# Places of edges in the order of sources: from bucket scans in the first layer to group-wise placing in the scatter pass

## The edit

Each placing now handles one group of 16 tiles for all 49 buckets at once: a mask of bucket x tile, row counts, a TensorE sum that gives the base of each row, a scan, and a sum over buckets. Groups 0 and 1 are placed in the first layer (beats 5 and 6), groups 2 to 48 in groups 0 to 23 of the scatter pass, two in each. The indices of the transfers are worked out by VectorE, group by group; GpSimd did it before for all of them at once. `posn` is turned and stored for the residual tiles at group 26 instead of 9.

```diff
+def count_rows(m, v, link, hit, bank, rowc, g):
+    n_s = [P, BLOCKS, G]
+    link(v.tensor_tensor(buckets_of(hit), m.blk[:, G * g:G * (g + 1)].unsqueeze(1).to_broadcast(n_s),
+                         bank[:, B_IOTA:B_IOTA + BLOCKS].unsqueeze(2).to_broadcast(n_s), ALU.is_equal))
+    return v.tensor_reduce(rowc, buckets_of(hit), AX.X, ALU.add)
+
+def base_of_rows(nc, m, bank, rowc):
+    base = bank[:, B_BASE:B_BASE + BLOCKS]
+    nc.tensor.matmul(base, m.above[:, :], rowc, start=True, stop=False)
+    return nc.tensor.matmul(base, m.const[:, C_ONE:C_ONE + P], m.run[:, :], start=False, stop=True)
+
+def place_rows(m, v, link, hit, upto, bank, rowc, ahead, g):
+    base, zero = bank[:, B_BASE:B_BASE + BLOCKS], bank[:, B_ZERO:B_ZERO + 1]
+    v.tensor_tensor(m.run[:, :], m.run[:, :], rowc, ALU.add)
+    link(v.tensor_tensor_scan(upto, hit, zero.to_broadcast([P, TILES]), 0.0, ALU.add, ALU.add))
+    link(v.tensor_tensor_scan(ahead, rowc, zero.to_broadcast([P, BLOCKS]), 0.0, ALU.add, ALU.add))
+    link(v.tensor_tensor(ahead, ahead, rowc, ALU.subtract))
+    link(v.scalar_tensor_tensor(base, base, -1.0, ahead, ALU.add, ALU.subtract))
+    for lo, hi in BUCKET_PARTS:                       # (0, 25), (25, 49)
+        here, place = buckets_of(upto)[:, lo:hi, :], buckets_of(bank[:, 0:(hi - lo) * G])
+        link(v.tensor_tensor(place, here, base[:, lo:hi].unsqueeze(2).to_broadcast([P, hi - lo, G]), ALU.add))
+        link(v.tensor_tensor(here, buckets_of(hit)[:, lo:hi, :], place, ALU.mult))
+    link(v.tensor_reduce(m.posn[:, G * g:G * (g + 1)], upto.rearrange("p (n s) -> p s n", s=G), AX.X, ALU.add))
...
 # phase_attend, VectorE
-                def rank_scan(n, half):
-                    base = so_far[:, :] if half else base_p[:, n:n + 1]
-                    link(v.tensor_tensor_scan(rank_bank, hit[:, n % 2, half * HALF:(half + 1) * HALF], zero_bank.to_broadcast([P, HALF]), base, ALU.add, ALU.add))
-                def rank_keep(n, half):
...
-                    link(v.copy_predicated(m.posn[:, here], hit[:, n % 2, here], rank_bank))
+                def first_places(g):
...
+                    count_rows(m, v, link, hit[:, :], bank[6], rowc[:, :], g).then_inc(places_ready, 1)
+                    dve.wait_ge(places_psum, 4 + g)
+                    place_rows(m, v, link, hit[:, :], trow[:, :], bank[6], rowc[:, :], ahead[:, :], g)
...
                     elif b.x == TABLES:
                         bucket_tables(1)
-                        for n in range(RANKED_EARLY):
-                            rank_bucket(n)
+                    elif b.x in PLACED_AT:
+                        first_places(PLACED_AT.index(b.x))
...
 # the calls of rank_scan, rank_keep and rank_bucket in each beat are gone
 # phase_scatter, GpSimd
-                link(p.tensor_tensor(aside[:, 0:TILES], aside[:, 0:TILES], m.posn[:, :], ALU.subtract))
-                link(p.tensor_tensor(away[:, :], away[:, :], aside[:, 0:TILES], ALU.mult))
-                link(p.tensor_tensor(away[:, :], away[:, :], m.posn[:, :], ALU.add))
-                link(p.tensor_copy(idx[:, :], away[:, :]))
-                link(p.tensor_tensor(aside[:, G:G + RES], aside[:, G:G + RES], m.posn[:, G:G + RES], ALU.add))
...
+                    if g < GROUPS:
+                        pool.wait_ge(idx_ready, g + 1)
 # phase_scatter, VectorE
+                def indices(link, g):
+                    here = slice(G * g, G * (g + 1))
+                    dve.wait_ge(put_link, PUT_LINKS)
+                    link(v.tensor_tensor(to_aside[:, :], aside[:, here], m.posn[:, here], ALU.subtract))
+                    link(v.tensor_tensor(to_aside[:, :], to_aside[:, :], away[:, here], ALU.mult))
+                    v.tensor_tensor(idx[:, here], to_aside[:, :], m.posn[:, here], ALU.add).then_inc(idx_ready, 1)
+                def place(g):
+                    if g < GROUPS:
+                        dve.wait_ge(rows_based, g - 1)
+                        place_rows(m, v, link, hit[:, :], upto[:, :], by_rows, rowc[:, :], ahead[:, :], g)
+                        indices(link, g)
...
                     v.tensor_tensor(OT[:, k, :, :], dstR[:, k, :, :], ...).then_inc(OT_ready, 1)
+                    if g < PLACED:
+                        count(2 * g + 2)
                     for q in range(QUADS):
...
                         v.tensor_tensor(cross[:, k, ...], ...).then_inc(back_ready, 1)
+                        if g < PLACED and q == 1:
+                            place(2 * g + 2)
+                            count(2 * g + 3)
+                    if g < PLACED:
+                        place(2 * g + 3)
 # phase_scatter, TensorE
+                        if g < PLACED and q % 2 == 1 and 2 * g + 2 + q // 2 < GROUPS:
+                            pe.wait_ge(rows_counted, 2 * g + 1 + q // 2)
+                            base_of_rows(nc, m, by_rows, rowc[:, :]).then_inc(rows_based, 1)
```

More of the change, by code:

```diff
@@ L175, in windows, with buckets_of @@
                                skip_runtime_bounds_check_because="each field is a block of nodes") for u in range(QUAD)]
+B_BASE, B_IOTA, B_ZERO = 400, 449, 511
+BUCKET_PARTS = [(0, 25), (25, BLOCKS)]
+def buckets_of(hit):
+    return hit.rearrange("p (n s) -> p n s", s=G)
+def count_rows(m, v, link, hit, bank, rowc, g):
[19 more added lines that the diff above has]
+    link(v.tensor_reduce(m.posn[:, G * g:G * (g + 1)], upto.rearrange("p (n s) -> p s n", s=G), AX.X, ALU.add))
 def pairs(engine, groups, emit):
@@ L414, in phase_nodes @@
         x_in = [sem(f"x_in{k}") for k in range(len(X_PARTS))]
[L415 to L419, removed]
+        chain, pe_w, pe_i, pe_t = (sem(n) for n in ("n_chain", "pe_w", "pe_i", "pe_tables"))
+        waug_ready, xt_psum, xt_ready, h_psum, h_ready = (
+            sem(n) for n in ("waug_ready", "xt_psum", "xt_ready", "h_psum", "h_ready"))
+        amask_ready, ff_ready, tables_ready, idx_done = (
+            sem(n) for n in ("amask_ready", "ff_ready", "tables_ready", "idx_done"))
         C = m.const
@@ L514, in _ @@
                 link(v.tensor_scalar(block_i[:, :], first_i[:, :], 7, None, ALU.arith_shift_right))
-                v.tensor_copy(first_f[:, :], first_i[:, :]).then_inc(first_ready, 1)
+                v.tensor_copy(first_f[:, :], first_i[:, :]).then_inc(tables_ready, 1)
                 node_rows(3)
@@ L520, in _ @@
                 node_rows(4)
-                dve.wait_ge(pe_f, 1)
+                dve.wait_ge(pe_t, 1)
                 half = TILES // 2
@@ L526, in _ @@
                     link(last)
-                v.tensor_tensor(cnt[:, 2:3], cnt[:, 0:1], cnt[:, 1:2], ALU.add).then_inc(cnt_ready, 1)
+                v.tensor_tensor(cnt[:, 2:3], cnt[:, 0:1], cnt[:, 1:2], ALU.add).then_inc(tables_ready, 1)
                 node_rows(5)
-                dve.wait_ge(pe_c, 1)
+                dve.wait_ge(pe_t, 2)
                 link(v.tensor_copy(crow[0:1, 0, :], bank[6][0:1, 0:RES]))
@@ L539, in _ @@
                 v.scalar_tensor_tensor(base[0:1, TILES:STEPS], crow[0:1, 3, :], float(P), crow[0:1, 2, :],
-                                       ALU.mult, ALU.add).then_inc(base_ready, 1)
+                                       ALU.mult, ALU.add).then_inc(tables_ready, 1)
                 node_rows(6)
@@ L546, in _ @@
                 v.tensor_copy(m.wtab[:, :], word_f[:, :])
-                dve.wait_ge(pe_b, 1)
+                dve.wait_ge(pe_t, 3)
                 for w in range(2):
@@ L608, in _ @@
                 pe.wait_ge(idx_done, 2)
-                pe.wait_ge(first_ready, 1)
+                pe.wait_ge(tables_ready, 1)
                 for w in range(2):
@@ L612, in _ @@
                                             first_f[0:1, w * TILES // 2:(w + 1) * TILES // 2], start=True, stop=True)
-                last.then_inc(pe_f, 1)
+                last.then_inc(pe_t, 1)
                 project(4)
                 project(5)
-                pe.wait_ge(cnt_ready, 1)
-                nc.tensor.matmul(bank[6][0:1, 0:RES], cnt[:, 2:3], C[0:RES, C_ID:C_ID + RES], start=True, stop=True).then_inc(pe_c, 1)
+                pe.wait_ge(tables_ready, 2)
+                nc.tensor.matmul(bank[6][0:1, 0:RES], cnt[:, 2:3], C[0:RES, C_ID:C_ID + RES], start=True, stop=True).then_inc(pe_t, 1)
                 project(6)
-                pe.wait_ge(base_ready, 1)
+                pe.wait_ge(tables_ready, 3)
                 for w in range(2):
@@ L622, in _ @@
                                             base[0:1, w * STEPS // 2:(w + 1) * STEPS // 2], start=True, stop=True)
-                last.then_inc(pe_b, 1)
+                last.then_inc(pe_t, 1)
 def phase_attend(nc, m):
@@ L669, in phase_attend @@
             sem(n) for n in ("turned", "filled", "meta_out", "s_chain", "p_chain", "o_chain", "border_ready", "factor_ready"))
[L670 to L673, removed]
+        blk, hit = m.blk, sb("hit", [P, TILES], I32)
+        trow = sb("trow", [P, TILES])
+        cntp, cumx = sb("cntp", [P, BLOCKS]), m.run
```

(101 more changed lines are left out.)

## What the kernel has to compute

```
# layer 0: attention
h = (x @ W_node.T).reshape(n, 8, 16)
score = leaky_relu(s_src[src] + s_dst[dst] + s_edge)
w = softmax of score over the edges of each dst
x = layernorm(x + elu(segment_sum(h[src] * w, dst)))
# layer 1: both directions
out  = segment_sum(x[src] * e, dst)
out += segment_sum(x[dst] * e, src)
x = layernorm(x + out)
```

## The kernel as it stood

| | before |
|---|---|
| time, median of 3 (lowest to highest) | 3427.51 us (3424.42 to 3432.09) |
| the profiled execution: its own time, its span | 3432.16 us, 3430.4 us |
| PE busy | 1810.0 us (53%) |
| DVE busy | 1952.2 us (57%) |
| ACT busy | 1330.9 us (39%) |
| POOL busy | 2360.7 us (69%) |
| mean granted TensorE clock | 0.697 |

### One profiled run, no edit

One profiled execution on the slowest core, in us unless ns is written; L12 is line 12 of the kernel. 1 busy time (PEld: TensorE's weight loads), 2 busy tenths in 40 slices (PEclk: granted clock), 3 DMA queues, 4 the chain that ended last, 5 costly groups with the idle time before them and its releaser, 6 DMA issues. The chain is left out here.

```text
span 3430.4 us, 54925 instructions
## 1 busy us (share of the span) xinstructions
PE 1810.0 (53%) x9969; PEld 1671.6 (49%) x9969; DVE 1952.2 (57%) x4934; ACT 1330.9 (39%) x3873; POOL 2360.7 (69%) x2463
## 2 busy tenths in 40 slices
PE   3277777777777734343333333320556555656553
PEld 3276776776677733233233223320455555555553
DVE  6877767777767684222222222220777776777677
ACT  1154444444444631000000000000677777777662
POOL 2777777777767315777777777777577777777771
PEclk8577667677767866665665665665787877777776
DMA  4333333333333136475566655652766666566551
GB/s 117 63 72 74 70 70 70 66 72 68 69 66 64 39 88 180 142 197 161 158 161 170 162 158 161 175 127 60 200 184 182 169 169 179 163 172 170 163 144 49
DMA packets 685049, 430.91 MB, mean 126 GB/s; under 512 B 185620, under 2 KB 643630, under 8 KB 684718
## 3 DMA queue, kind: packets, MB, share of 16 engines
q1 hardware_dynamic: 603666, 255.15, 30.5%
q0 software_dynamic: 78336, 170.81, 18.2%
q10 hardware_dynamic: 2716, 1.37, 0.1%
HBM read 349.12 MB, written 77.99 MB: 125 GB/s over the span
## 5 line engine op out<-in xcount | busy, mean ns | idle before, releaser
L1588 POOL DMA_INDIRECT rows_by_src<-cross,idx_s x784 | 750.8, 958 | 293.3 <-issue 287.8
L798 POOL DMA_INDIRECT ring<-h_rows,src_idx x784 | 756.1, 964 | 272.8 <-issue 234.2
L1475 POOL DMA_INDIRECT share<-x_rows,src_idx x784 | 739.8, 944 | 263.4 <-issue 223.1
L1729 PE MATMUL bank<-acc_odd,OT_s 128*128 x1664 | 358.8, 389 | 695.1 <-DVE OT_s L1699 548.0
L1729 PEld LDWEIGHTS bank<-acc_odd,OT_s 128*128 128x128 f32 x1664 | 319.8, 273 | 734.6 <-issue 721.3
L1926 DVE TENSOR_TENSOR acc<-acc,bank 128x128 f32 x1664 | 464.9, 287 | 203.7 <-issue 118.9
L2000 PE MATMUL bank<-share,O_c 128*128 128x128 f32 x1568 | 307.1, 357 | 474.0 <-DVE share L1970 465.7
L1704 DVE TENSOR_TENSOR cross<-ea_s,bank 128x512 f32<-128x512 f32 x208 | 143.1, 688 | 722.1 <-DMA rows_by_src<-cross,idx_s 652.3
L2000 PEld LDWEIGHTS bank<-share,O_c 128*128 128x128 f32 x1568 | 266.5, 256 | 509.8 <-DVE share L1970 411.1
L1611 ACT COPY cross<-srcT 128x4 f32<-128x4 f32 x196 | 38.0, 197 | 912.1 <-DMA rows_by_src<-cross,idx_s 912.1
L1262 PE MATMUL bank<-ring,O_b 128*128 128x136 f32 x1664 | 341.3, 363 | 94.0 <-DVE ring L1155 85.3
(11 more groups left out here) (301 smaller groups left out, 2574.0 us busy)
## 6 DMA issues: line engine op xcount, KB each, us to landing
srow<-rows_by_src SPq DMA_DIRECT2D x98, 576.0 KB
dstR<-in_dst SPq DMA_DIRECT2D x98, 512.0 KB, 9.4
ea_s<-in_ea SPq DMA_DIRECT2D x98, 512.0 KB, 11.9
ea_c<-in_ea SPq DMA_DIRECT2D x98, 512.0 KB
ring<-h_rows,src_idx POOLq DMA_INDIRECT x784
rows_by_src<-cross,idx_s POOLq DMA_INDIRECT x784, 4.1
share<-x_rows,src_idx POOLq DMA_INDIRECT x784
ef<-in_ea SPq DMA_DIRECT2D x49, 128.0 KB
```

Of the source, the lines that this page charges most:

```text
L798: nc.gpsimd.indirect_dma_start(ring[:, x % RING, s, :], None, m.H, bass.IndirectOffsetOnAxis(ap=at, axis=0)).then_inc(rows_in[x % RING], 16)
L1475: nc.gpsimd.indirect_dma_start(m.got_rows[:, k, s, :], None, m.X1, at).then_inc(m.got[2 * QUADS + QUADS * k + q], 16)
L1588: p.indirect_dma_start(m.S, bass.IndirectOffsetOnAxis(ap=at, axis=0), cross[:, k, s, :], None).then_inc(put[k][q], 16)
L1729: last = nc.tensor.matmul(bank[q][:, u * P:(u + 1) * P], OT[:, k, QUAD * q + u, :], m.x1[:, bass.ds(blocks[u], 1), :].rearrange("p b f -> ...
```

## On the chip

Run time went up by 1.8%.

| | before | after |
|---|---|---|
| time, median (lowest to highest) | 3429.8 us (3424.42 to 3433.97), 4 runs | 3490.88 us (3486.91 to 3497.65), 4 runs |
| ratio, 95% interval | | 1.0181 (1.0157 to 1.0205) |
| span of the profiled execution | 3430.4 us | 3485.1 us |
| first transfer of the scatter pass starts | 1306.7 us | 1240.9 us |
| last transfer of the scatter pass starts | 2355.9 us | 2407.6 us |

The change makes the kernel slower by 1.8%. By "the pass" I mean from here on the stretch from the first to the last indirect transfer of the scatter pass. The three stretches of the two spans say where: -65.8 us before the first transfer of the scatter pass, +117.5 us inside the pass, +3.0 us behind it; the sum is +54.7 us, the difference of the spans.

What follows compares the result with a forecast made beforehand. GpSimd was taken to bound the first layer, and VectorE to become the scatter pass's limit. The terms 3427.5 - 60 + 70 + 2 gave 3439 us; it predicted 3438 us, 8 in 10 between 3388 and 3486.

Steps and rivals of the forecast that it cites:

- The first layer gives back 60 us, 35 to 75: First layer: scans leaving VectorE return ring waits and part of the drain, less two early placings; 60 us, 35 to 75.
- The indices moved into the node phase add 2 us: Node phase: working out transfer indices there adds about 2 us to the kernel.
- One placing costs 8.7 us: Scatter pass: one placing takes VectorE 8.7 us, including 0.3 us of chain waits.
- 22.4 were forecast: Scatter pass: VectorE needs 5.0 + 17.4 = 22.4 us a group, before short waits for TensorE.
- With short waits for TensorE about 23.1 us: Scatter pass: with short waits for TensorE, VectorE needs about 23.1 us a group, against GpSimd's 20.2.
- The sum, +70 us in the pass: Scatter pass: VectorE's excess over GpSimd, 2.9 us in each of 24 groups, adds 70 us.
- The way to the other side: Scatter pass placings cost only 8.0 us (+24), first layer returns 70 us: about 3383 us; chance of faster 0.36.

## Review

### Why the prediction failed

The main cause: in the 24 groups of the scatter pass that carry two placings each, VectorE has more to do than GpSimd. GpSimd needs 20.2 us to issue a group's 16 transfers; with two placings in a group VectorE was busy 22.1 us and idle 3.2 us, so a group took 25.3 us. 5.1 us in 23.5 groups (47 placings, two at a time) are 120 us; measured, from the first to the last transfer of the pass, were 117.5. The first layer gave back 65.8 us, too little. With the same placings spread over 40 groups the pass took 1049.3 us instead of 1166.7, and the kernel 3373.8 us, 1.7% faster than before the change.

Step by step:

- The first layer gives back 60 us, 35 to 75. It gave 65.8 us (in the profiles of two further kernels with the same first layer 59.9 and 57.9). The reasoning held: the bucket scans with their masks and copies had kept VectorE busy 194 us, but GpSimd's gathers pace the layer at about 1.25 us each, so only its ring waits (48.2 us, now 0.6) and part of the drain behind the last gather came back. The last gather starts 42.6 us earlier, and the drain from there to TensorE's last sum shrank from 144.3 to 120.5 us. With the scans put back the start of the scatter pass moved 92 us later.
- The indices moved into the node phase add 2 us. From TensorE's last sum to the first transfer it took 71.4 us before and 72.0 us after.
- One placing costs 8.7 us, 0.3 us of it gaps between chained operations. Its operations alone took 8.9 us and not 8.4. The strided sum over buckets (784 elements, read at a step of 16) took 1.46 us and not 0.95, the scan of 784 elements 1.78 and not 2.0; the second error makes up for less than half of the first. Outside its waits for TensorE VectorE needed 22.1 us busy and 0.8 us of gaps, 22.9 us a group, where 22.4 were forecast.
- "With short waits for TensorE about 23.1 us" a group. This is the step that failed: it gave 0.7 us a group to these waits. They took 2.3 us. TensorE can only start on a group's rows once VectorE has made the mask; in the group traced near 1515 us it starts 0.9 us after that, VectorE's first product starts 2.2 us after TensorE's start and the second 1.9 us after the first, and VectorE has 1.9 us of other work and one product of 0.69 us meanwhile. With the next mask made before the second placing the same waits fell, over 500 us, from 46.4 to 5.9 us, and the kernel took 3437.8 us. (That this is the time forecast for the changed kernel is chance: it is another order, almost without the waits that the forecast had in it.)
- The sum, +70 us in the pass, was too small by 47 us. The 1.6 us a group missing in the waits are some 38 us of it, and the 0.5 us a group missing in VectorE's own work some 12 us. Without those 38 us the kernel would have taken about 3453 us by this estimate, inside the range (3486 us at most). The direction, slower, was right.
- The way to the other side was added up wrongly: with placings of 8.0 us a group would need 21.7 us by the same sum, 1.5 us above GpSimd, so +36 us and not +24, and 3395 us and not 3383.

Why did the trace before not warn of it? There VectorE's products waited for TensorE too, but mostly for something later. In it, from 1500 to 2400 us (total, times, longest):

```profile
DVE cross L1704 <- DMA rows_by_src<-cross,idx_s: 579.2, 152, 9.4
...
DVE cross L1704 <- PE bank L1729: 24.4, 11, 8.2
```

VectorE had 15 us a group to spare and reached each product long before the transfers had freed its buffer. That wait ended last and covered the one for TensorE, of which only 24.4 us in 900 show. While an engine has slack such a wait is free, as with the placings spread over 40 groups: VectorE waited 50.2 us for TensorE in 500 us and the pass was no longer than before. Once the engine is the limit, every microsecond of it is paid.

Was it contention between VectorE and GpSimd? The traces do not bear that out: a transfer of the scatter pass took 958 ns before and after, and GpSimd held its full pace of 80 transfers in 100 us beside a VectorE that was 75% busy with one placing a group. The Trainium skill, "SBUF — State Buffer", section "Summary: rules for kernel authors", says that if VectorE is in its 2-port mode, or reads two inputs from SBUF while the GpSimd operation reads SBUF, the second one to issue is blocked until the first is done. These runs hardly test that: the long two-input operations of a placing take one input from a PSUM bank, and only five short ones of some 0.2 us take both from SBUF.

Nor was a low TensorE clock enough to make the pass long: the granted clock over the stretch with two placings a group was 0.61 to 0.64, and the order with the next mask ahead ran faster at 0.55 to 0.60. How much shorter the waits of 2.3 us would be at a higher clock was not measured.

### What to carry to other kernels

Before work is moved onto an engine that looks idle, add up that engine's period in the new stage, its waits for others included, and compare it with the period of what paces the stage; what stands above is paid in every round, what stands below is free. If it does not fit, spread it thinner before giving it up: here the same 47 placings cost 117 us at two a group and nothing at about 1.2 a group. And where an engine becomes the limit, look in its order for a result that another engine waits for, and make it one long operation earlier; here, making the next group's mask before the second placing was worth 54 us.

### What the runs showed of the hardware

A sum whose input is read at a step of 16 fp32 elements took 1460 ns for 784 elements; the sum over the same number of elements in a row took 971 ns (int32 input). I had expected the two to cost nearly the same (0.95 and 0.9 us). The Trainium skill, "SBUF — State Buffer", section "Door 1: The DMA port swizzle", says that each access that crosses into another 16-byte line pays a penalty, so that 4 fp32 elements is as far as one can stride for free; the 1.5-fold time here agrees in kind only, as the two sums differ also in input type and in the number of results (16 and 49).

A scan took 1781 ns for 784 elements beside 964 ns for a comparison of 784: 1.85 times as long. The Trainium skill, "DVE: opcode table, instruction layouts, handler registers and perf-mode slots", section "6. Datapath and trigger behaviour", says that the built-in scan runs at half throughput, and the trace agrees nearly.
